# Row minima and row sums of an attention kernel: spread by TensorE and applied after the output projection, in place of round trips through DRAM

**Trace summary.** How to read it: one execution, slowest core, us unless ns; L and a number is a source line. 1 busy time by engine, 2 the same in 40 slices (tenths; PEclk the granted TensorE clock), 3 DMA queues, 4 the chain that set the end, 5 groups by cost and what they waited for, 6 DMA issues and landing times.

```text
span 2310.8 us, 24049 instructions
## 1 busy us (share of the span) xinstructions
PE 1635.4 (71%) x7139; PEld 1284.1 (56%) x7139; DVE 1625.4 (70%) x2926; ACT 1242.2 (54%) x2409; POOL 1272.1 (55%) x1113
## 2 busy tenths in 40 slices
PE   5676676767767777777765767668767568678676
PEld 3455555555546565655644655556545456566564
DVE  7776677776766666877755666677856558688784
ACT  3445455556545555656644545556654346566565
POOL 6655667775644544555643544545555335556464
PEclk8887788878878888898897888889887879898888
DMA  4312311222342122122113212202212132321101
GB/s 164 97 40 29 48 29 37 49 49 55 46 53 51 35 51 48 28 60 56 48 37 58 51 23 58 44 21 67 47 46 53 37 49 44 69 39 33 37 10 46
DMA packets 130451, 112.09 MB, mean 49 GB/s; under 512 B 73872, under 2 KB 99984, under 8 KB 130128
## 3 DMA queue, kind: packets, MB, share of 16 engines
q1 hardware_dynamic: 126576, 100.29, 21.1%
q0 software_dynamic: 3744, 10.26, 1.6%
HBM read 91.61 MB, written 24.98 MB: 50 GB/s over the span
## 4 chain that ended last, share of the span: by engine, by line
DMA 29%; DVE 10%; PE 5%; issue 3%; POOL 2%; ACT 2%; SPq 0%; POOLq 0%; DVEq 0%; ACTq 0%
DMA inv_of<-row_inv 10%; DMA min_of<-row_min 8%; DMA min_rows<-min_of 4%; DMA inv_rows<-inv_of 3%; DVE pT_lo L1350 2%; PE st_bank L1437 2%; DMA expert_raw<-in_w_proj 2%; DVE t_same L1305 1%; DVE chunk_min L1338 1%; PE bank L1437 1%; DMA y_of<-rows,row_to 1%; POOL lane_sum L942 1%; DVE bank L1335 1%; POOL oT L949 1%; ACT st_bank L1069 1%
## 5 line engine op out<-in xcount | busy, mean ns | idle before, releaser
L942 POOL TENSOR_TENSOR lane_sum<-lane_sum,pT_raw 128x512 f32<-128x512 f32 x420 | 600.7, 1430 | 202.3 <-ACT pT_raw L1079 177.3
L1350 DVE TENSOR_TENSOR pT_lo<-pT_raw,pT_hi 128x512 fp32r<-128x512 f32 x544 | 502.4, 933 | 152.9 <-ACT pT_hi L1086 151.6
L1437 PE MATMUL st_bank<-qT_hi,kT_hi 128*128 128x512 f32 x544 | 262.8, 483 | 341.6 <-ACT st_bank L1069 341.0
L1069 ACT ACTIVATE st_bank<-min_rows 128x512 f32<-128x512 f32 x480 | 284.4, 596 | 322.5 <-DMA min_rows<-min_of 316.4
L1079 ACT ACTIVATE pT_raw<-st_bank 128x512 f32<-128x512 f32 x544 | 322.8, 594 | 191.3 <-PE st_bank L1437 76.7
L1086 ACT ACTIVATE pT_hi<-pT_raw 128x512 fp32r<-128x512 f32 x544 | 338.3, 627 | 60.4 <-PE o_bank L1437 53.6
L1437 PEld LDWEIGHTS st_bank<-qT_hi,kT_hi 128*128 128x128 f32 x544 | 118.2, 217 | 403.4 <-ACT st_bank L1069 388.1
L1437 PE MATMUL o_bank<-pT_hi,v_hi 128*128 128x512 f32 x544 | 240.5, 442 | 65.7 <-DVE pT_lo L1350 57.7
L1338 DVE TENSOR_REDUCE chunk_min<-bank 128x1 f32<-128x512 f32 (+1 forms) x384 | 242.1, 648 | 30.8 <-PE bank L1515 30.5
L949 POOL TENSOR_TENSOR oT<-oT,inv_rows 128x512 f32<-128x512 f32 x63 | 82.9, 1316 | 289.1 <-DMA inv_rows<-inv_of 288.2
L1437 PE MATMUL st_bank<-qT_lo,kT_hi 128*128 128x512 f32 x544 | 241.2, 443 | 0.0
(11 more groups left out here) (176 smaller groups left out, 3779.4 us busy)
## 6 DMA issues: line engine op xcount, KB each, us to landing
min_rows<-min_of SPq DMA_DIRECT2D x64, 256.0 KB, 4.6
inv_rows<-inv_of SPq DMA_DIRECT2D x63, 256.0 KB, 4.8
norm_rows<-kept_tables SPq DMA_DIRECT2D x24, 384.0 KB
made_tables<-kept_tables SPq DMA_DIRECT2D x24, 384.0 KB, 5.2
kept_tables<-made_tables SPq DMA_DIRECT2D x16, 384.0 KB, 3.5
rows<-xs SPq DMA_DIRECT2D x23, 258.0 KB, 3.0
expert_raw<-in_w_fc SPq DMA_DIRECT2D x23, 256.0 KB, 3.4
expert_raw<-in_w_proj SPq DMA_DIRECT2D x23, 256.0 KB, 5.1
```

The costliest lines, as they stand in the source:

```text
L942: pool.tensor_tensor(total, pT_raw[:, (m - 1) % RAW_RING] if j == 1 else total, pT_raw[:, m % RAW_RING], ALU.add).then_inc(summed, 1)
L1069: act.activation(st_bank[m % ST_BANKS][:], masked_min[:] if j == t else min_rows[:, t % 2], ACT.Copy, scale=-1.0)\
L1350: dve.tensor_tensor(pT_lo[:, m % PT_RING], pT_raw[:, m % RAW_RING], pT_hi[:, m % PT_RING].bitcast(F32), ALU.subtract).then_inc(pt_lo_done, 1)
L1437: ins = pe.matmul(out_ap, s, m, start=(start and done == 1), stop=(stop and done == last), skip_group_check=seeded_bank)
```

**Timings so far.**

- time, median of 3 runs (lowest to highest): 2317.14 us (2312.96 to 2319.57)
- the profiled execution: time, span: 2312.64 us, 2310.8 us
- busy: TensorE matmuls (PE): 1635.4 us, 71% of the span
- busy: VectorE (DVE): 1625.4 us, 70%
- busy: ScalarE (ACT): 1242.2 us, 54%
- busy: GpSimd (POOL): 1272.1 us, 55%
- mean granted TensorE clock: 0.853 of full speed
- chain that ended last, by engine: DMA 29%; DVE 10%; PE 5%; issue 3%; POOL 2%; ACT 2%

**Computes.**

```python
def _L0_attn_ref(x, w_qkv, w_o, q_norm_w, q_norm_b, k_norm_w, k_norm_b):
    ...
    q = _layernorm(q, q_norm_w, q_norm_b)
    k = _layernorm(k, k_norm_w, k_norm_b)
    ...
    q = _rope(q, cos, sin)
    k = _rope(k, cos, sin)
    rep = H // KV
    k = jnp.repeat(k, rep, axis=1)
    v = jnp.repeat(v, rep, axis=1)
    scores = jnp.einsum('bhqd,bhkd->bhqk', q, k) / math.sqrt(D)
    causal = jnp.tril(jnp.ones((S, S), bool))
    scores = jnp.where(causal[None, None], scores, -jnp.inf)
    attn = jax.nn.softmax(scores, axis=-1)
    out = jnp.einsum('bhqk,bhkd->bhqd', attn, v)
    out = out.transpose(0, 2, 1, 3).reshape(B, S, H * D)
    out = out * jax.nn.sigmoid(gate)
    return out @ w_o.T
...
x = x + _L0_attn_ref(xn, ...) + _L0_ffn_ref(xn, ...)
```

**Change tried.**

- The row bounds are spread inside the chip: four transposes of a broadcast column on TensorE (`MU`) fill a PSUM bank, and ScalarE copies it to `min_rows` (`mu_take`). The DRAM store and load are gone.
- The row sums come from four matmuls of `lane_sum` with a column of ones (`SUMT`), one column for each head. `inv` takes their reciprocals. The inverse sums are not spread: the projection leaves each head's part unscaled in its own half of a bank (`OUT` in two steps of two heads), and `out_add` multiplies each head's part by the inverse sum of its row while it adds it to `acc`, four additions a tile in place of one. The GpSimd multiplication of `oT` and its DRAM trip are gone.
- The lane sums (`psum`) move from GpSimd to VectorE, with the running total in PSUM (`lane_bank`), and the low parts (`p_lo`) move from VectorE to GpSimd.
- The rings of `pT_raw` and of `pT_hi`, `pT_lo` have four places in place of three, and four shared PSUM banks are left in place of five. The plan has other due times, so the steps stand in another order.

The diff, cut (the numbers of `BEGIN` and `DUE` and the declarations of semaphores are left out):

```diff
@@ -51,10 +51,10 @@
 LN_EPS = 1e-5
 QK_EPS = 1e-6
 MASKED = -3.0e38
-NBANK = 5
+NBANK = 4
 ST_BANKS = 2
-RAW_RING = 3
-PT_RING = 3
+RAW_RING = 4
+PT_RING = 4
 QUAD = 4
 QW = HG * D
 WCOLS = 2 * QW + 2 * D
...
 FREED_BY = {"Q": "q_take", "KV": "v_lo", "G": "tanh", "QT": "q_lo", "KT": "k_lo", "OUT": "out_add",
             "A": "max", "H": "hid_lo", "Y": "y_take", "XS": "xs_lo", "XT": "xT_lo", "L": "logit_copy",
-            "LT": "route", "RANK": "pos", "SUMT": "sums", "INVB": "og"}
+            "LT": "route", "RANK": "pos", "MU": "mu_take", "SUMT": "inv"}
 
 APPROX_US = {128: 0.11, 256: 0.122, 384: 0.178, 512: 0.235}
...
@@ -268,14 +266,14 @@
                     at = first + (last - first) * (h + chunk_start(t, c) / ((t + 1) * P)) / HG
                     add("pe A", ("A", g, t, h, c), APPROX_US[w], [("k_hi", g, t)], at)
                     add("dve A", ("max", g, t, h, c), (0.2 if c == count - 1 else 0.07) + w / 960,
-                        [("A", g, t, h, c), old(t2, "mu_store")], at)
+                        [("A", g, t, h, c), old(t2, "MU")], at)
             mu = ("max", g, t, HG - 1, count - 1)
             if count > 1:
                 mu = ("min", g, t)
                 add("dve A", mu, 0.2, [("max", g, t, HG - 1, count - 1)], last)
-            add("sp mu", ("mu_store", g, t), 0.45, [mu], last - 20, 2)
-            add("sp mu", ("mu_load", g, t), 0.45, [("mu_store", g, t), old(t2, "seed", t2[1]) if t2 else None], last - 20, 256)
-            add("pool mask", ("masked", g, t), 1.27, [("mu_load", g, t), old(t1, "seed", t1[1]) if t1 else None],
+            add("pe MU", ("MU", g, t), 0.44, [mu], last + DUE["mu"])
+            add("act mu", ("mu_take", g, t), 0.48, [("MU", g, t), old(t2, "masked")], last + DUE["mu"])
+            add("pool mask", ("masked", g, t), 1.27, [("mu_take", g, t), old(t1, "seed", t1[1]) if t1 else None],
                 b + (after - b) * t / (t + 1) + DUE["masked"])
 
             for j in range(t + 1):
@@ -284,43 +282,31 @@
                 def back(kind, k):
                     return (kind, *every[m - k]) if m >= k else None
 
-                add("act seed", ("seed", g, t, j), 0.48, [("mu_load", g, t), ("masked", g, t) if j == t else None,
+                add("act seed", ("seed", g, t, j), 0.52, [("mu_take", g, t), ("masked", g, t) if j == t else None,
                     back("exp", ST_BANKS), ("bits",)], at + DUE["seed"])
                 add("pe S", ("st", g, t, j), 0.695, [("seed", g, t, j), ("k_lo", g, t)], at)
                 freed = [back("p_lo", RAW_RING)]
                 if m >= RAW_RING:
                     g0, t0, j0 = every[m - RAW_RING]
                     freed.append(("psum", g0, t0, 1 if t0 and not j0 else j0))
-                add("act S", ("exp", g, t, j), 0.5, [("st", g, t, j)] + freed, at + DUE["exp"])
-                add("act PT", ("p_hi", g, t, j), 0.5, [("exp", g, t, j), back("pv", PT_RING)], at + DUE["p_hi"])
-                add("dve PT", ("p_lo", g, t, j), 0.6, [("p_hi", g, t, j)], at + DUE["p_lo"])
+                add("act S", ("exp", g, t, j), 0.48, [("st", g, t, j)] + freed, at + DUE["exp"])
+                add("act PT", ("p_hi", g, t, j), 0.52, [("exp", g, t, j), back("pv", PT_RING)], at + DUE["p_hi"])
+                add("pool PT", ("p_lo", g, t, j), 1.3, [("p_hi", g, t, j)], at + DUE["p_lo"])
                 if j or not t:
-                    add("pool sum", ("psum", g, t, j), 1.27, [("exp", g, t, j), old(t2, "SUMT") if t2 and j < 2 else None],
+                    add("dve sum", ("psum", g, t, j), 0.64, [("exp", g, t, j), old(t1, "SUMT") if t1 and j == t else None],
                         at + DUE["psum"])
                 add("pe PV", ("pv", g, t, j), 0.695, [("p_lo", g, t, j), ("v_lo", g, t), old(t1, "og0") if t1 and not j else None],
                     at + DUE["pv"])
 
-            add("pe SUMT", ("SUMT", g, t), 0.43, [("psum", g, t, t)], after + DUE["sumt"])
-            add("dve sums", ("sums", g, t), 0.85, [("SUMT", g, t), old(t2, "inv_store")], after + DUE["sumt"])
+            add("pe SUMT", ("SUMT", g, t), 0.9, [("psum", g, t, t)], after + DUE["sumt"])
+            add("dve inv", ("inv", g, t), 0.15, [("SUMT", g, t), old(t2, "out_add", HG // 2 - 1)], after + DUE["sumt"])
             add("dve og0", ("og0", g, t), 0.6, [("pv", g, t, t), ("tanh", g, t // QUAD, HG - 1), old(t2, "og_lo")],
                 after + DUE["og0"])
-            if (g, t) == LAST_TILE:
-                add("pe INVB", ("INVB", g, t), 0.44, [("sums", g, t)], after + DUE["sumt"])
-                for p in range(HG // 2):
-                    add("dve out", ("og", g, t, p), 0.33, [("INVB", g, t), ("og0", g, t)], after + DUE["og"])
-                    add("act og", ("og_hi", g, t, p), 0.3, [("og", g, t, p), old(t1, "OUT")], after + DUE["og"])
-                    add("dve og", ("og_lo", g, t, p), 0.33, [("og_hi", g, t, p)], after + DUE["og"])
-                add("pe OUT", ("OUT", g, t), 0.72, [("og_lo", g, t, 0), ("wo_lo", g)], after + DUE["out"])
-                add("pe OUT", ("OUT_rest",), 0.72, [("og_lo", g, t, 1)], after + DUE["out"])
-                add("dve out", ("out_add", g, t), 0.34, [("OUT_rest",)], after + DUE["out_add"])
-            else:
-                add("sp inv", ("inv_store", g, t), 0.45, [("sums", g, t)], after - 20, 2)
-                add("sp inv", ("inv_load", g, t), 0.45, [("inv_store", g, t), old(t2, "og")], after - 20, 256)
-                add("pool og", ("og", g, t), 1.27, [("og0", g, t), ("inv_load", g, t)], after + DUE["og"])
-                add("act og", ("og_hi", g, t), 0.52, [("og", g, t), old(t1, "OUT")], after + DUE["og"])
-                add("dve og", ("og_lo", g, t), 0.6, [("og_hi", g, t)], after + DUE["og"])
-                add("pe OUT", ("OUT", g, t), 1.44, [("og_lo", g, t), ("wo_lo", g)], after + DUE["out"])
-                add("dve out", ("out_add", g, t), 0.34, [("OUT", g, t)], after + DUE["out_add"])
+            add("act og", ("og_hi", g, t), 0.52, [("og0", g, t), old(t1, "OUT", HG // 2 - 1)], after + DUE["og"])
+            add("dve og", ("og_lo", g, t), 0.6, [("og_hi", g, t)], after + DUE["og"])
+            for p in range(HG // 2):
+                add("pe OUT", ("OUT", g, t, p), 0.72, [("og_lo", g, t), ("wo_lo", g)], after + DUE["out"])
+                add("dve out", ("out_add", g, t, p), 0.72, [("OUT", g, t, p), ("inv", g, t)], after + DUE["out_add"])
 
         for q in range(T // QUAD):
             b, after = begin[g, q * QUAD], begin[g, q * QUAD + 1]
...
         st_bank = [ctx.enter_context(nc.psum_tensor(f"st_bank{b}", [P, CHUNK], F32)) for b in range(ST_BANKS)]
         o_bank = ctx.enter_context(nc.psum_tensor("o_bank", [P, CHUNK], F32))
+        lane_bank = ctx.enter_context(nc.psum_tensor("lane_bank", [P, CHUNK], F32))
 
         def bank(*step):
             return banks[bank_of[step]]
...
                     sp.dma_start(rotary(g, t)[:, 0:3], kept_tables[t]).then_inc(tables_back[t % 2], 16)
-                elif kind == "mu_store":
-                    g, t = a
-                    n = g * T + t
-                    if len(chunks_of(t)) > 1:
-                        w.wait_ge(min_done, number["min", g, t])
-                    else:
-                        w.wait_ge(chunk_min_done, number["max", g, t, HG - 1, 0])
-                    sp.dma_start(min_of[n].rearrange("h q -> q h"), row_min[:, t % 2], allow_slow_non_contiguous=True)\
-                        .then_inc(min_stored[t % 2], 16)
-                elif kind == "mu_load":
-                    g, t = a
-                    n = g * T + t
-                    w.wait_ge(min_stored[t % 2], 16 * (n // 2 + 1))
-                    if n >= 2:
-
-                        g2, t2 = tile_before(g, t, 2)
-                        w.wait_ge(seeded, tile_number[g2, t2, t2] + 1)
-                    sp.dma_start(min_rows[:, t % 2], min_of[n].rearrange("h q -> (h q)").partition_broadcast(P))\
-                        .then_inc(min_back[t % 2], 16)
-                elif kind == "inv_store":
-                    g, t = a
...
-                elif kind == "psum":
-                    g, t, j = a
-                    n, m = g * T + t, tile_number[g, t, j]
-                    w.wait_ge(exp_done, m + 1)
-                    if j < 2 and n >= 2:
-
-                        w.wait_ge(filled, fill["SUMT", *tile_before(g, t, 2)])
-                    total = lane_sum[:, t % 2]
-                    if j == 0:
-                        w.wait_ge(wg_lo_done, 2)
-                        pool.tensor_scalar(total, pT_raw[:, m % RAW_RING], 1.0, None, ALU.mult).then_inc(summed, 1)
-                    else:
-                        w.wait_ge(summed, number[step] - 1)
-                        pool.tensor_tensor(total, pT_raw[:, (m - 1) % RAW_RING] if j == 1 else total, pT_raw[:, m % RAW_RING],
-                                           ALU.add).then_inc(summed, 1)
-                elif kind == "og":
-                    g, t = a
-                    n = g * T + t
```

(170 more changed lines are left out.)

40 lines of the change are left out of this document (11 added, 29 removed), and 9 rows, old and new, of the table BEGIN.

**Estimate beforehand.** No engine was taken to bound the kernel; waits for DRAM trips were: 260 us from the bounds' trip, less 81 us of TensorE work, plus a little from the sums' trip, about 190 off 2317, so 2130 us (2030 to 2250, 8 in 10).

**Outcome.** The edit saved 18.2% of the run time.

The changed kernel takes 1894.57 us (1890.57 to 1894.97), where the kernel before takes 2315.05 us on the same chip: a ratio of 0.8178, 95% interval 0.816 to 0.8197.

A forecast was written before the change was run, and what follows sets the result against it.

The forecast's parts named there:

- the trip of the inverse sums was taken for hidden: Waits for the inverse sums' DRAM trip overlap with the bounds' waits; only a little more gain was counted for them.
- 260 us for the bounds' trip: ScalarE, before seeding score tiles: about 260 of its 316 us of waiting for the row bounds should go.
- 25% of the chain, 578 us: Four DMA groups of the two DRAM trips hold this part of the last-ending chain; the whole was not counted on.
- TensorE's load was forecast to grow by 81 us: TensorE gains 256 transposes at 316 ns, 81 us, and comes to about 1720 us.
- the forecast of 190 us: Whole kernel: 260 us from the bounds' trip less 81 us of TensorE work, plus a little from the inverse sums.
- the 316 ns of one: Price of each new TensorE transpose for the row bounds, four in place of each trip.
- denser stretches would lower the clock: A lower granted clock in denser stretches would take back part of the gain; no size given.
- the cap which the prediction set: TensorE would be 81% busy after the change, so the chain's whole 578 us was not counted on.
- VectorE was forecast at 1490 us: VectorE falls from 1625 us: loses 502.4 of low parts, gains 325 of lane sums and about 256 additions at 0.4 us.
- GpSimd, forecast unchanged at 1272: GpSimd exchanges 682 us of lane sums and 83 of scaling for 544 low parts at 1.43 us, 778 us.
- The rival that was named, a slower low part on GpSimd: Between exp and product with v: 0.5 us later per tile, 270 us back, about 2400 us; any slowdown given 0.07.

**Why the prediction was right in direction and too small by more than half.**

**The main cause.** The two round trips through DRAM set the pace of the kernel before, and taking them out is the whole gain. With both trips taken out and nothing else changed, the kernel took 1860.34 us where the kernel before took 2496.9 us and the changed kernel 1894.05 us on the same chip. On the chip of the forecast the changed kernel took 1894.57 us and the kernel before 2315.05 us. The trip of the inverse sums goes together with GpSimd's multiplication behind it (63 of them, 82.9 us busy), and both trips with their DMAs in the one sync queue; no run here parts a trip's length from these.

**The step that failed: the trip of the inverse sums was taken for hidden.** The prediction counted 260 us for the bounds' trip, from ScalarE's wait of 316.4 us, said that the waits for the inverse sums overlap with these, and added only a little for them, some 10 us. The runs show two trips of like weight. On a chip where the kernel before took 2496.9 us, it took 2235.67 us without the bounds' trip alone and 2224.11 us without that of the sums alone, 261 and 273 us or 10.5% and 10.9% less. With the bounds' trip already gone, that of the sums was worth 375 us (2235.67 - 1860.34). The same shares of 2315 us are 242 and 253 us; this is an estimate, as neither run was made on the chip of the forecast. So the 260 us for the bounds were about right, and the term of the sums was mis-sized. The profile before had said so twice. GpSimd waited nearly as long for the inverse sums as ScalarE for the bounds:

```profile
POOL oT L949 <- DMA inv_rows<-inv_of: 288.2, 54, 10.9
```

And in the chain that ended last the inverse sums' two groups stood at 10% and 3%, the bounds' at 8% and 4%: one trip followed the other. A store and a load of the bounds took 8.07 and 5.19 us from 1500.59 us on, and some 10 us behind them the chain has (start us, us, what):

```profile
1523.55 9.74 DMA inv_of<-row_inv
1533.31 3.09 DMA inv_rows<-inv_of
```

**The chain's shares are not the gain.** The prediction read 25% of the chain, 578 us, for the four groups. They are 25% of the span, and the chain of the kernel before could be followed only through the second half of it, so within that part they are about half. In the kernel with both trips and only the exchange of VectorE and GpSimd work, the chain covers the whole span, and the four groups hold 20 + 14 + 9 + 5 = 48% of 2418.6 us, 1161 us. Without the trips, and with four places in the rings, that kernel took 1848.15 us where it had taken 2420.17: 572 us, half of the chain's share. With the trips gone the other work is what is waited for: VectorE was 92% busy in the run without the trips and nothing else.

**The two together give more than their sum.** 637 us against 261 + 273 = 534. With one trip left, its engine waited long for it: GpSimd 444.5 us for the inverse sums, ScalarE 481.5 us for the bounds. The kernel before, on the first chip, had 288.2 and 316.4; the kernel with the exchange alone, with both trips and on a slower chip, 311.0 and 419.5. It fits that part of what one removal frees is spent in the other's wait, but these runs differ in the chip or in the exchange as well, so that is argued and not shown.

**TensorE's load was forecast to grow by 81 us, and it fell by 40.5.** This is the other large part of the miss. In TensorE's terms the forecast of 190 us is 271 us less waiting and 81 us more work; measured were 377.8 us less waiting and 40.5 us less work. Three things were wrong in it. The 256 transposes were priced at the 316 ns of one, but such transposes overlap: the row from which the 316 ns came has 47.1 us for 256 of them, and the new ones took 39.4. The sums, now 512 products with a column of ones at 71.8 us in place of 256 transposes at 47.1, were left out. And the rest of TensorE's work became some 104 us cheaper (40.5 + 39.4 + 71.8 - 47.1), where the prediction held that denser stretches would lower the clock: the mean granted clock rose from 0.853 to 0.903 (0.94 in the run without the trips and nothing else), as the engine no longer stands still at each trip. In the kernel before, a wait of 6.94 us for the bounds was followed by a stretch at clock 0.57, and a matmul of 0.39 us took 0.80. The first matmul of a score tile, before and after:

```profile
L1437 PE MATMUL st_bank<-qT_hi,kT_hi 128*128 128x512 f32 x544 | 262.8, 483 | 341.6 <-ACT st_bank L1069 341.0
```

```profile
L1381 PE MATMUL st_bank<-qT_hi,kT_hi 128*128 128x512 f32 x544 | 240.6, 442 | 6.2 <-ACT st_bank L1010 5.1
```

It follows that the cap which the prediction set, TensorE 81% busy, was none: it came out at 84%, and at 85% in the run without the trips and nothing else.

**VectorE was forecast at 1490 us and came out at 1651.** The terms that the prediction gives, 1625 less 502.4 and more 325 and 102, add up to 1550 and not to 1490. Of the lane sums, 364 of 480 took 696 ns, near the 678 forecast, but the 56 that add two inputs in SBUF took 984, and all came to 354 us. The output additions took 123.1 us for 102. The rotation's multiplications, 320 instructions on 128 x 128 elements with data and tables both in SBUF, went from 163.6 us to 280.1 us. Before:

```profile
L1305 DVE SCALAR_TENSOR_TENSOR t_same<-t_same,rstd,made_tables 128x128 f32<-128x128 f32 x200 | 109.3, 610 | 3.3 <-POOL rstd L907 1.9
L1305 DVE SCALAR_TENSOR_TENSOR t_same<-t_same,rstd,norm_rows 128x128 f32<-128x128 f32 x120 | 54.3, 517 | 1.5 <-POOL rstd L907 0.8
```

After, their means are 911 and 983 ns. With the exchange alone undone in the changed kernel they took 201.0 us, so some 79 us of the growth come from the exchange; the run without the trips and nothing else, dense but with no exchange, has 195.8. The trace shows when they are slow. In the changed kernel the 149 of them that hardly overlapped with a GpSimd instruction (by less than a fifth of their time) took 343 ns in the mean and none over 418; the other 171 took 1456 ns in the mean and up to 6.8 us. In the kernel before it is 344 ns for 215 and 1047 ns for 105. The Trainium skill, "SBUF — State Buffer", section "Who interferes with whom", says that a VectorE operation with both inputs in SBUF contends with GpSimd's reads; these traces agree, though no run here stopped GpSimd. So the exchange took 51 us off VectorE (1702.2 us without it, 1651.0 with it), where the prediction's terms for it, 502.4 us less and 325 us more, come to 177. GpSimd, forecast unchanged at 1272, came out at 1193, as its low parts took 1346 ns and not 1430.

**What the other parts of the change were worth.** The change also exchanged work between VectorE and GpSimd, gave the rings four places and set new begin and due times. With the exchange undone and all else kept, the kernel took 1877.37 us; with the begin and due times of the kernel before, 1848.15 us. The changed kernel is at 1894. So in the new order the exchange costs about 1%, and the new order itself about 2.5% (ratios 0.7506 and 0.7407 against 0.7586). The exchange's worth hangs on what stands around it: in the order of before, without the trips, it and the rings of four give 0.6% (1848.15 us against 1858.68 on one chip), and with both trips in it gave 3% (2420.17 us for 2498.7). Why the new order is slower was not sought.

**The rival that was named, a slower low part on GpSimd, did not come true.** It would have cost 270 us and brought 2400 us. GpSimd took 1346 ns for one, and still waited 483.6 us for ScalarE's high parts; TensorE's product with v waited 3.5 us in all for the low parts.

**What to carry to other kernels.**

Where every engine works in a fixed order, look for every round trip through DRAM in the chain that ended last, store and load together, and not only for the one whose wait on one engine is largest: two trips in a row each count. The chain says which trips are waited for and how they compare, but its share is no price; first see what part of the span it covers, and ask what is waited for once the trip is gone. Here a 2 KB store and a broadcast load of 13 us together, twice a tile, were worth a quarter of the time on two chips (2498.7 to 1858.68 us and 2496.9 to 1860.34 us), while on the first chip the whole change gave 18%. Four transposes (39.4 us for the 64 tiles, 0.62 us each time) and a copy (0.60 us) do the same for the bounds. Count what new work adds by its busy time and not by the length of one overlapping instruction. Time the parts of a compound change apart, and in the order in which they will run: here the exchange, the rings and the new order together cost 34 us of what the trips had brought, and the old order with the exchange and the rings was the fastest.

**What the runs showed of the hardware that was not expected.**

The kernel with the trips differs from chip to chip: 2315 us on the first, 2498.7 and 2496.9 us on the two others, where the changed kernel took 1894.57 and 1894.05 us. The sync queue's waits for a trip's store, of the kernel before on the first chip, then of the two kernels with one trip on the third, and of the kernel with both trips and only the exchange on the second:

```profile
SPq L781 <- DMA min_of<-row_min: 525.1, 63, 12.0
SPq L796 <- DMA inv_of<-row_inv: 485.2, 61, 11.7
```

```profile
SPq L777 <- DMA inv_of<-row_inv: 584.3, 61, 12.8
```

```profile
SPq L765 <- DMA min_of<-row_min: 606.1, 62, 13.3
```

```profile
SPq L782 <- DMA min_of<-row_min: 585.9, 62, 12.3
SPq L797 <- DMA inv_of<-row_inv: 555.1, 60, 13.3
```

That is 8.3 and 8.0 us of waiting for a store (bounds, inverse sums) on the first chip, 9.8 and 9.6 us on the third, 9.5 and 9.3 us on the second. 127 trips that are each 1.5 us longer are 190 us, near the 182 us by which the kernel before is slower on the third; on the second 127 times 1.2 us are 152 us, of 184. This is suggestive only, as the kernel before has no profile on either chip and the kernels compared are not the same. These stores write one 4-byte element for each partition and head. The Trainium skill, "DMA: Bandwidth & Descriptors", section "Rules for kernel authors", says that a non-contiguous last dimension lowers to one descriptor for each element; the packets under 512 B agree, 73872 in the kernel before and 4784 in the changed one.
